# Causal attention rebuilt with plain and turned scores in 64-row tiles, one bank of sums a batch, and quotients spread through memory

### What does this kernel compute?

```python
x = x + _L1_attn_ref(_layernorm(x, axis=-1), L1_attn_Wq, L1_attn_Wk, L1_attn_Wv, L1_attn_Wo)

def _L1_attn_ref(x, Wq, Wk, Wv, Wo):
    HEADS, D_MODEL, D_V = (16, 128, 64)
    D_K = D_MODEL // HEADS
    B, T, _ = x.shape
    scale = jnp.asarray(np.sqrt(D_K), x.dtype)
    q = (x @ Wq).reshape(B, T, HEADS, D_K).transpose(0, 2, 1, 3)
    k = (x @ Wk).reshape(B, T, HEADS, D_K).transpose(0, 2, 1, 3)
    v = (x @ Wv).reshape(B, T, HEADS, D_V).transpose(0, 2, 1, 3)
    scores = jnp.einsum('bhqd,bhkd->bhqk', q, k) / scale
    causal = jnp.triu(jnp.ones((T, T), dtype=bool), k=1)
    scores = jnp.where(causal, jnp.asarray(-jnp.inf, scores.dtype), scores)
    attn = jax.nn.softmax(scores, axis=-1)
    ctx = jnp.einsum('bhqk,bhkd->bhqd', attn, v)
    out = ctx.transpose(0, 2, 1, 3).reshape(B, T, HEADS * D_V)
    return out @ Wo
```

### What was edited?

`attention` and the `prep` ahead of it are replaced by one stage, `causal_attention`. Heads go in pairs, one pair on partitions 0 to 63 and 64 to 127 (48 rows of bf16 parts and 3 rows for the row maximum each). A pair takes three slots of tiles (512 wide; 384 wide; 256 and 128 wide), so a batch has 24 slots and the stage 192. The scores are made twice: plain, for the maxima, seven slots ahead; and turned (keys on partitions), with the maximum already taken off through extra rows, so that ScalarE's exponential writes the turned probabilities directly. Masks are added by matmuls with an identity. The values matmul now has the values as weights and the probabilities as the moving side. Row sums of all 16 heads of a batch gather in one PSUM bank through matmuls with ones; one reciprocal is taken for each batch (in four pieces), stored to memory, and read back broadcast over partitions; VectorE multiplies the heads' outputs by it. Normalisation, projections and output projection are tasks spread over the slots, all through one PSUM bank `psX`. The queries' and keys' bf16 parts go to memory and back to be laid out.

```diff
-def attention(nc, name, W, kind, xnt, S, X, out):
...
+def causal_attention(nc, name, W, X, SPREAD, INV):
+    LEAD, BEHIND = 7, 2
+    PAIRS, DV = HEADS // 2, 64
+    SLOTS = 3 * PAIRS
+    NS = NB * SLOTS
+    RING = 5
+    PTB = 7
+    QROWS = 6 * HD
+    EPS = 1e-5
+    QS, KS = (0, 1, 2, 0, 1, 0), (3, 3, 3, 4, 4, 5)
+    STATS_AT, NORM_AT, SCALE_AT = 18, 21, 9
+    PIECES = 4
+    TASK = {(0, 0): ("n", 0), (1, 0): ("q", 0), (3, 0): ("k", 0)}
+    TASK.update({(i, 0): ("v", j) for j, i in enumerate((12, 13, 15, 16, 18, 19, 21, 22))})
+    TASK.update({(18 + k, 1): ("y", k) for k in range(TILES)})
...
+    def ring(n, what, e):
+        if n < 0:
+            return 2 * (n + LEAD) + e
+        if n < both:
+            return 2 * LEAD + 4 * n + (2 if what == "T" else 0) + e
+        return 2 * LEAD + 4 * both + 2 * (n - both) + e
     with Stage(nc, name) as st:
...
+        qA = st.sb("qA", [128, 2, PAIRS, T], BF16)
+        kA = st.sb("kA", [128, 2, PAIRS, T], BF16)
+        pT = st.sb("pT", [128, PTB, 2, T])
+        spreadi = st.sb("spreadi", [128, PAIRS, T])
+        psR = [st.ps(f"psR{r}") for r in range(RING)]
+        psO = st.ps("psO")
+        psD = st.ps("psD")
+        psX = st.ps("psX")
...
+                def spread_inverse(b):
+                    if b >= 1:
+                        sp.wait_ge(inverse_in, 64 * b)
+                    sp.wait_ge(inverted, PIECES * (b + 1))
+                    sp.dma_start(INV, ri[0:128:8]).then_inc(inverse_out, 16)
+                    if b >= 1:
+                        sp.wait_ge(heads_scaled, PAIRS * b)
+                    sp.wait_ge(inverse_out, 16 * (b + 1))
+                    for e in range(2):
+                        for u in range(2):
+                            src = INV[4 * (2 * u + e):4 * (2 * u + e) + 4]
+                            out = spreadi[64 * e:64 * e + 64].rearrange("p (q u) t -> p u q t", u=2)[:, u]
+                            sp.dma_start(out, src.unsqueeze(0).to_broadcast([64, 4, T])).then_inc(inverse_in, 16)
...
+                def scores(n):
+                    u = n + LEAD
+                    b, m, c = u // SLOTS, u % SLOTS // 3, u % 3
+                    s = b % 2
+                    x = [ring(n, "S", e) for e in range(2)]
+                    ps = [psR[i % RING] for i in x]
+                    for e in range(2):
+                        ring_free(x[e])
+                        used[x[e]] = "S", 2 * u + e + 1
+                        if c < 2:
+                            L = T - 128 * c
+                            pe.matmul(ps[e][:, L - 128:L], ident16[:], mask16[:, 0, 0], start=True, stop=False,
+                                      skip_group_check=True)
+                        else:
+                            pe.matmul(ps[e][:, 128:384], ident16[:], mask16[:, 0].rearrange("p w k -> p (w k)"),
+                                      start=True, stop=False, skip_group_check=True)
+                    if u % SLOTS == 0:
+                        pe.wait_ge(spread[s], 64 * (b // 2 + 1))
+                    for j, at in blocks(c):
+                        it, L = 3 - j, T - 128 * j
+                        for e in range(2):
+                            r = slice(64 * e, 64 * e + 64)
+                            ins = pe.matmul(ps[e][:, at:at + L], qA[r, s, m, it * 128:it * 128 + 128], kA[r, s, m, 0:L],
+                                            start=False, stop=True, skip_group_check=True)
+                            if j != 2:
+                                ins.then_inc(scores_ready[e], 1)
+                def turned(n):
+                    b, m, c = n // SLOTS, n % SLOTS // 3, n % 3
+                    s, P = b % 2, n // 3
+                    x = [ring(n, "T", e) for e in range(2)]
+                    ps = [psR[i % RING] for i in x]
+                    for e in range(2):
+                        ring_free(x[e])
+                        used[x[e]] = "T", 2 * n + e + 1
+                    if c == 0:
+                        pe.wait_ge(queries_ready, P + 1)
+                    for j, at in blocks(c):
+                        L = T - 128 * j
+                        for e in range(2):
+                            r = slice(64 * e, 64 * e + 64)
+                            pe.matmul(ps[e][:, at:at + L], kA[r, s, m, j * 128:j * 128 + 128], qT[r, P % 2, j * 128:T],
+                                      start=(j != 3), stop=False, skip_group_check=True)
+                    for e in range(2):
+                        if c < 2:
+                            ins = pe.matmul(ps[e][:, 0:128], ident16[:], mask16[:, 1, 0], start=False, stop=True,
+                                            skip_group_check=True)
+                        else:
+                            ins = pe.matmul(ps[e][:].rearrange("p (w k) -> p w k", w=2)[:, :, 0:128], ident16[:], mask16[:, 1],
+                                            start=False, stop=True, skip_group_check=True)
+                        ins.then_inc(turned_ready[e], 1)
+                def values(n):
+                    b, m, c = n // SLOTS, n % SLOTS // 3, n % 3
+                    s, P, buf = b % 2, n // 3, n % PTB
+                    pe.wait_ge(exp_done, 2 * n + 2)
+                    if c == 0:
+                        if P >= 1:
+                            pe.wait_ge(heads_out, P)
+                        if m == 0:
+                            pe.wait_ge(values_ready, 8 * (b + 1))
+                        if m == 1 and b >= 1:
+                            pe.wait_ge(sums_out, b)
+                    tiles = (c,) if c < 2 else (2, 3)
+                    at = (0, 0, 0, 256)
+                    for j in tiles:
+                        L = T - 128 * j
+                        for e in range(2):
+                            h = (2 * m + e) * DV
+                            ins = pe.matmul(psO[64 * e:64 * e + 64, 128 * j:T], va[:, s, j, h:h + DV],
+                                            pT[:, buf, e, at[j]:at[j] + L], start=(j == 0), stop=(j == 3))
+                    for j in tiles if m % 2 else ():
+                        L = T - 128 * j
+                        for g in range(4):
+                            ins = pe.matmul(psD[32 * g:32 * g + 32, 128 * j:T], ones[:, m // 2],
+                                            pT[:, (n - 3 if g < 2 else n) % PTB, g % 2, at[j]:at[j] + L],
+                                            start=(j == 0 and m == 1), stop=(j == 3 and m == PAIRS - 1), skip_group_check=True,
+                                            tile_position=(0, 32 * g))
+                    ins.then_inc(values_done, 1)
+                def misc(n, late):
+                    kind, a, j = task(n, late)
+                    if uses(n, late):
+                        pe.wait_ge(misc_free, uses(n, late))
+                    if kind == "n":
+                        pe.wait_ge(norm_done, a + 1)
+                        for k in range(TILES):
+                            ins = pe.transpose(psX[:, k * 128:(k + 1) * 128], xn[:, k], ident[:])
+                    elif kind in ("q", "k"):
+                        pe.wait_ge(xT_done, a + 1)
+                        ins = pe.matmul(psX[:], (wq if kind == "q" else wk)[:], xT[:, a % 2], start=True, stop=True)
+                    elif kind == "v":
+                        ins = pe.matmul(psX[:], xT[:, a % 2, j // 2 * 128:j // 2 * 128 + 128], wv[:, j % 2],
+                                        start=True, stop=True)
+                    elif kind == "m":
+                        pe.wait_ge(rows_ready, a + 1)
+                        b, m = a // PAIRS, a % PAIRS
+                        pe.matmul(psX[:], ident16[:], qA[:, b % 2, m], start=True, stop=False, skip_group_check=True)
+                        for k in range(TILES):
+                            ins = pe.matmul(psX[:, k * 128:(k + 1) * 128], mz[:, a % 2, k].rearrange("p e r -> p (e r)"),
+                                            ident16[:], start=False, stop=(k == TILES - 1), skip_group_check=True)
                     else:
+                        pe.wait_ge(heads_scaled, PAIRS * (a + 1))
+                        for m in range(PAIRS):
+                            ins = pe.matmul(psX[:, 0:D], oU[:, a % 2, m, j * 128:(j + 1) * 128], wo[:, m],
+                                            start=(m == 0), stop=(m == PAIRS - 1))
+                    ins.then_inc(misc_ready, 1)
+                for n in range(FIRST, LAST):
+                    if task(n, 0):
+                        misc(n, 0)
+                    if 0 <= n + LEAD < NS:
+                        scores(n)
+                    if 0 <= n < NS:
+                        turned(n)
+                    if 0 <= n - BEHIND < NS:
+                        values(n - BEHIND)
+                    if task(n, 1):
+                        misc(n, 1)
+            @block.scalar
...
+                def probabilities(n, e):
+                    c = n % 3
+                    x = ring(n, "T", e)
```

(301 more changed lines are left out.)

537 lines of the change are left out of this document (80 added, 457 removed).

### What did one profiled run look like?

One profiled execution on the slowest core, in us unless ns is written; L12 is line 12 of the kernel. 1 busy time (PEld: TensorE's weight loads), 2 busy tenths in 40 slices (PEclk: granted clock), 3 DMA queues, 4 the chain that ended last, 5 costly groups with the idle time before them and its releaser, 6 DMA issues. The chain is left out here.

```text
span 5682.1 us, 86698 instructions
## 1 busy us (share of the span) xinstructions
PE 3882.7 (68%) x28466; PEld 2717.7 (48%) x28506; DVE 2797.0 (49%) x7339; ACT 1845.5 (32%) x3943; POOL 2025.8 (36%) x2114
## 2 busy tenths in 40 slices
PE   4836999997567743788888868346553654588756
PEld 2733666665364631667777746236322643122234
DVE  3434555555234633655556636343533462477571
ACT  0523444442252111445444312114010411356511
POOL 4453222221473435544454024355003524121114
PEclk8867999998787855888899979557865765799955
DMA  3337888884241033000000000233102433211034
GB/s 126 70 60 215 250 251 244 244 249 154 61 50 23 14 86 62 5 13 7 7 7 5 3 27 12 85 85 51 47 6 99 82 87 84 68 65 61 32 99 96
DMA packets 462954, 467.56 MB, mean 82 GB/s; under 512 B 46390, under 2 KB 429823, under 8 KB 461791
## 3 DMA queue, kind: packets, MB, share of 16 engines
q1 hardware_dynamic: 374076, 384.55, 22.3%
q0 software_dynamic: 83840, 69.21, 7.6%
q10 hardware_dynamic: 4608, 8.39, 0.4%
HBM read 265.01 MB, written 222.18 MB: 86 GB/s over the span
## 5 line engine op out<-in xcount | busy, mean ns | idle before, releaser
L1194 ACT ACTIVATE a_p<-a_t,a_nm 128x512 f32<-128x512 f32 (+3 forms) x512 | 290.8, 568 | 523.4 <-DVE a_nm L1288 522.7
L1079 PE MATMUL a_psO<-a_va,a_pT 128*128 128x64 f32 x2560 | 375.3, 282 | 66.5 <-DVE a_o L1315 66.5
L3808 DVE CUSTOM_DVE_ANT_0 a_t<-a_psR,a_pos 128x512 f32<-128x512 f32 x512 | 332.2, 686 | 166.9 <-DMA a_pos<-PR 68.3
L3701 ACT ACTIVATE a_pT<-a_psR 128x1024 f32<-128x1024 f32 x256 | 262.1, 1024 | 423.7 <-PE a_psR L3615 423.7
L1079 PEld LDWEIGHTS a_psO<-a_va,a_pT 128*128 128x128 f32 x2560 | 360.8, 209 | 72.0 <-DVE a_o L1315 53.3
L1288 DVE CUSTOM_DVE_ANT_0 a_t<-a_psS,a_mask 128x512 f32<-128x512 f32 (+3 forms) x512 | 250.7, 490 | 262.0 <-PE a_psS L1032 234.1
L1801 DVE TENSOR_REDUCE a_mx<-a_psR 128x2 f32<-128x1024 f32 x256 | 301.0, 1220 | 97.4 <-PE a_psR L1640 86.2
L1732 ACT ACTIVATE a_pT<-a_psR 128x1024 f32<-128x1024 f32 x256 | 260.9, 1024 | 218.3 <-PE a_psR L1658 214.9
L4466 POOL DMA_INDIRECT X<-m_ys,m_xi x156 | 245.8, 1576 | 182.3 <-ACT m_ys L4602 133.8
L3609 PE MATMUL a_psR<-a_ident,a_t 128*128 128x128 f32 x2048 | 295.1, 290 | 9.5 <-ACT a_pT L3701 7.9
L1298 DVE COPY a_pT<-a_psT 128x512 f32<-128x512 f32 (+3 forms) x512 | 251.8, 492 | 81.8 <-PE a_psT L1052 11.0
(11 more groups left out here) (550 smaller groups left out, 10331.8 us busy)
## 6 DMA issues: line engine op xcount, KB each, us to landing
PR<-a_rp SPq DMA_DIRECT2D x96, 766.0 KB, 5.7
a_pos<-PR SPq DMA_DIRECT2D x64, 768.0 KB, 6.7
a_pos<-PR SPq DMA_DIRECT2D x64, 512.0 KB, 6.3
XS<-in_XS_fill_dram SPq DMA_DIRECT2D x8, 2574.0 KB, 12.6
m_xs<-XS SPq DMA_DIRECT2D x32, 528.0 KB, 6.5
PR<-a_rp SPq DMA_DIRECT2D x32, 510.0 KB, 5.1
r_wgu<-in_L_wgu_dram SPq DMA_DIRECT2D x64, 192.0 KB
m_x<-X SPq DMA_DIRECT2D x16, 512.0 KB, 5.6
```

What stands on the lines that cost most here:

```text
L1079: ins = pe.matmul(psO[0][:, h * DV:(h + 1) * DV], pT[:, u % 3, j * 128:(j + 1) * 128], va[:, qs, j, h * DV:(h + 1) * DV], start=(j == 0), ...
L1194: ins = a.activation(p[:, u % 4, 0:L], src[:, 0:L], ACT.Exp, bias=nm[:, u % 4, 0:1], scale=-1.0, accum_out=rs[:, it, h:h + 1])
L3701: a_.activation(pT[:, n % PTB, 2 * pair:2 * pair + 2], psR[ring["T", n, pair] % RING][:], ACT.Exp).then_inc(exp_done, 1)
L3808: v.tensor_tensor_reduce(out=t[:, n % 4, g], in0=psR[ring["S", n, pair] % RING][:, e], in1=pos[:, it, g], scale=1.0, scalar=-3e38, op0=ALU ...
```

### How fast was the old version?

| | |
|---|---|
| median of 3 runs | 5743.27 us (5743.1 to 5769.53) |
| profiled execution | 5684.45 us, span 5682.1 us |
| busy share over the span: PE / PE weight loads / VectorE / ScalarE / GpSimd | 68% / 48% / 49% / 32% / 36% |
| mean granted TensorE clock | 0.783 |

### What was predicted before the run?

TensorE was taken to bound the causal stage: loop 595 us, setup about 50 and serial end 40 make 685, against some 1,095 before, a saving of 410. Predicted 5,330 us, between 5,240 and 5,440.

### Faster or slower?

New time over old: 0.9705, so faster.

The changed kernel takes 5551.98 us (median of 10 runs, 5520.42 to 5598.54) and the kernel before 5735.68 us in the same comparison. The ratio is 0.9705, with a 95% interval of 0.9661 to 0.9748: faster by 184 us by the medians and by about 170 us by the ratio, with an interval of about 145 to 194. Medians in this document are over all runs, ratios over the fast ones alone, so the two differ somewhat. The forecast was 5,330 us, with 5,440 as its upper bound; the direction held, the size did not.

The account below looks back on a forecast made before the run.

Parts of the forecast that it names:

- The direction: Whole kernel: faster, chance 0.96 (same 0.01, slower 0.03); the causal stage falls from some 1,095 us to 685, saving 410.
- this trip: Queries' and keys' parts through memory: counted in the stage's setup of about 50 us, with no term in the loop.
- TensorE bounds the loop: Causal stage's loop: TensorE sets the pace at 3.1 us a slot, 192 slots, 595 us; VectorE and ScalarE stay behind.
- the scores: Loop, per pair of heads: plain and turned scores, about 2,300 columns each, plus 1,024 for maxima, take 2.4 us.
- Values: Loop, per pair of heads: 1,280 columns of float32 values matmuls take 2.5 us.
- row sums: Loop, per pair of heads: float32 sums cost half as much again as the values, 1.25 us.
- projections: Loop: ten float32 projections of 512 columns and 32 of 128 add 18 us a batch, 0.75 a slot.
- The columns side by side: Loop's score matmuls: a pair's two heads run together in two row groups, 0.22 us per bf16 pair of 512 columns.
- The rival of the forecast: Loop: paired 64-row tiles run in turn and psX stalls TensorE; 5.3 us a slot, kernel 5,770 us; slower given 0.03.
- The setup: Start of the causal stage: setup with its trip through memory costs about 50 us.
- The tail: End of the causal stage: serial reciprocal, broadcast, scaling, projection and store cost 40 us.
- The quotients through memory: Reciprocal and broadcast of the row sums: counted only within the stage's serial end of 40 us.

### Why was the prediction wrong in size and right in direction?

**The direction: held, for the reason forecast.** The new stage gives TensorE less to do: it was busy for 837 us in the old loop of 970, and for 599 in the new one of 774. The whole stage, with its preparation, went from about 1,095 us to 892, a saving of 203 where 410 was forecast, and the kernel from 5735.68 us to 5551.98.

**The main cause of the shortfall.** The queries' and keys' bf16 parts go to memory and back to be laid out, once a batch. The forecast of 5,330 us counted this trip once, in the setup, and put it at nothing in the loop, without a reason. That is the step that failed: in the loop the trip made TensorE wait for 151 us. The twelve stores that lay the parts out name a destination of 2 x 64 x 512, and the trace shows them on about two of 16 DMA engines: share 0.14, 48 GB/s, 2.6 us for each store of 128 KB. They take 33 us a batch, the loads behind them come late, and TensorE waits for the keys, 23 to 24 us in each of six batches and 9.4 us in one. With each store cut in two by halves of the partitions, so that the outermost extent is 64, the wait was 0.5 us and the kernel took 5360.11 us and not 5551.98. With the same number of stores cut by columns, the extent still 2, it took 5568.52 us. The forecast of 5,330 us is 30 us below the kernel without this fault, and 222 us below the kernel with it.

**TensorE bounds the loop: held, with a sum that came out partly by luck.** Apart from the wait for the keys, TensorE sets the pace: with the stores on enough engines the loop takes 610 us (3.18 for each of its 192 slots), and TensorE is busy for 593 of them, VectorE for 292 and ScalarE for 301. The forecast of 595 us was 2.8 us of work a slot (538 us) and 0.3 of idling (57). Measured were 3.09 of work (593) and 0.09 of idling (17). So the work was put 55 us too low and the idling 40 too high, and only their sum was good to 15 us.

The term that was too low is the scores. The forecast gave a pair of heads 2.4 us for its plain and turned scores, their masks and the maxima, by columns at 0.22 us for 512. In the trace the scores and masks take 1.02, 0.91 and 0.98 us in the three slots of a pair, counted from the first mask matmul to the first values matmul (2601.22 to 2602.24 in the rows below), and the maxima 0.45. Together that is 3.4 us a pair, about 60 us more over the 64 pairs. The short matmuls make the difference. Two of 128 columns take 0.21 us, where 256 columns at the forecast's pace are 0.11. Whether that is their length or the change between full and half-height tiles was not separated. Values (2.6 us a pair for 2.5), row sums (1.3 for 1.25) and projections (18.5 us a batch for 18) were sized well.

```profile
2601.22 0.28 PE L975 MATMUL a_psR<-a_mask,a_ident 128*128 128x128 bf16 x2
2601.43 0.39 PE L986 MATMUL a_psR<-a_kA,a_qA 64*128 64x512 bf16 x2
2601.66 0.33 PE L1006 MATMUL a_psR<-a_qT,a_kA 64*128 64x256 bf16 x4
2601.92 0.39 PE L1013 MATMUL a_psR<-a_mask,a_ident 128*128 128x256 bf16 x2
2602.24 1.08 PE L1035 MATMUL a_psO<-a_pT,a_va 128*64 128x512 f32 x4
```

**The columns side by side: held.** The forecast took the two heads of a pair to run together in 64-row tiles. In the rows above the pair of score matmuls of 512 columns (L986) starts 0.23 us ahead of the next group. In the kernel before, one such matmul alone starts 0.21 us ahead of the next, so two in turn would take 0.42:

```profile
2901.94 0.38 PE L1031 MATMUL a_psS<-a_kA,a_q 128*128 128x512 bf16 x1
2902.15 0.38 PE L1032 MATMUL a_psS<-a_kB,a_q 128*128 128x512 bf16 x1
```

The Trainium skill says the same on the page "TensorEngine Tiling (Array Packing)", section "Key Properties": different tiles can execute in parallel. The rival of the forecast, that they would not run together, that the single bank psX would hold TensorE up in each slot and that a slot would take 5.3 us, did not occur: with the stores cut by halves TensorE waits for psX for 12 us in all 192 slots.

**The wait and what it costs beyond itself.** The loop took 774 us against a forecast of 595. Of these 179 us, 151 are the wait for the keys, 15 are the sum being low (610 for 595), and 13 remain (774 − 151 − 610). They are of the size of what the clock costs. In the 25 us around a stop the granted clock is 0.52, near the lower level of 1.2 GHz; the loop as a whole has 0.89, and 1.00, 2.4 GHz, when the stops are gone. The slot right after a stop takes 6.4 us, and a slot with the same work away from one 3.9: an estimate of 15 us over the six long stops. No run had the stops without the lower clock.

```profile
2535.00:2560.00 25.00, 6.35 (x22) 1.59 (x23) 1.29 (x2) 0.87 (x2) 0.00 (x0) 0.52 0.40 75
```

**The setup: wrong by 32 us, more than half of it for the same reason.** It was put at 50 us with its trip through memory, as long as the setup of the stage it replaces. It takes 82, and 64 with the stores cut by halves: 18 of the 32 us are the slow stores. What the other 14 are was not separated.

**The tail: held.** Forecast 40 us, measured 36.

**The quotients through memory: a minor part.** They were forecast to cost something in the tail alone. With the trip left out and the heads multiplied by ones, and the stores as they are, the kernel took 5479.38 us, 73 us less. In the profiled executions the loop is 70 us shorter (64 of them TensorE's wait for the keys, 87 us for 151, as the slow stores start and drain earlier) and the tail 14, the time that VectorE waits there for the quotients. The setup is 6 us longer, 4 of them for filling the quotients' buffer with ones. In the loop VectorE waits only 11 us for the quotients in all.

### What carries over to other kernels?

When a transfer goes off and comes back inside a pipelined loop, add up its queue time (number of transfers x time to drain one) and set it against the time between the producer and the first user, even when the engine sum says that there is room. Read the DMA share beside the GB/s while such transfers run: here a steady, low share (0.14 at 48 GB/s) with a queue that issued slowly meant few engines and not a full memory, and the place to look was the outermost extent of the destination's access pattern. When a forecast is added up from work and idling, check both against the profile: here the sum was right within 15 us and neither part was. A sibling stage whose code looks alike (4 x 32 rows) is no evidence for the new shape (2 x 64 rows): the rate halved with the extent, from 94 to 48 GB/s.

### What did the runs show of the hardware that was not expected?

- Stores of 128 KB in rows of 1 KB went at 48 GB/s with an outermost extent of 2 (DMA share 0.14) and at 94 GB/s with 4 (share 0.28). Stores of 64 KB with an extent of 64 went at 102 GB/s (share 0.42), one issue every 0.63 us; what they would reach with faster issue was not tried.
- The queue shows it as slow issue. The first two stores of the stage's setup are issued in 1.18 us together, the later ones take 2.6 us each. That fits a full queue, where issue goes at the pace at which one store drains: 128 KB at 48 GB/s are 2.7 us.
- After a stop of TensorE of about 23 us the granted clock was at its lower level, and the first 6 us of work ran at about half speed. A wait of 1.7 us in the kernel with the stores cut by halves was followed by 3.4 us at that level too, once in the whole loop.
- Pairs of bf16 matmuls of 512 columns in 64-row tiles started 0.23 us ahead of the next group, but two of 128 columns took 0.21 us: short matmuls cost more than their columns suggest.
